# Bias product ahead of the first convolution, its weights spread group by group, six warm-up products for eight, and chunk 1 seeded with the bias

### What does this kernel compute?

```python
# x (128, 64, 1024), c (128, 128), fside (64,)
y = conv1d(x, weight, taps=9, padding=4, groups=4)
y = y + (c @ c_weight.T)[:, :, None] + fside[None, :, None]   # one bias for an image and a channel
base   = y @ base_W.T
logits = y @ gate_W.T                                         # 28 experts, top 2, softmax
h      = (y @ lora_A) * gate * 2.0                            # rank 8 for each expert
out    = x + base + h @ lora_B
```

### What was edited?

The four bias products come ahead of chunk 0 in place of behind it. VectorE repeats the condition weights in four copies of 128 columns, one for each group, and each bias product waits for its own copy. The warm-up has six products in place of eight, and their order of banks is changed so that bank 0 of `ps_y`, which the bias products write, is not among them. Chunk 1 is seeded by ScalarE as chunks 2 and 3 are, so that VectorE adds the bias for chunk 0 alone.

```diff
-UNSEEDED = 2
+UNSEEDED = 1
-WARM_UP = 8
+WARM_UP = 6
...
             def make_bias():
-                pe.wait_ge(cond_repeated, 1)
                 for g in range(GROUPS):
+                    pe.wait_ge(cond_repeated, g + 1)
                     last = nc.tensor.matmul(ps_y[:, 0, g * IMAGES:(g + 1) * IMAGES],
                                             condw_rep[:, g, :, :].rearrange("p t o -> p (t o)"), cond_sb[:, 0:IMAGES],
                                             start=True, stop=True)
...
             for i in range(WARM_UP):
-                last = nc.tensor.matmul((ps_x, ps_y)[i // CONV_BANKS][:, i % CONV_BANKS, :], ones[:, :],
+                last = nc.tensor.matmul((ps_x, ps_y)[i % 2][:, CONV_BANKS - 1 - i // 2, :], ones[:, :],
                                         ones[:, :].unsqueeze(1).to_broadcast([P, BANK // P, P]), start=True, stop=True)
             last.then_inc(warmed, 1)
 
+            make_bias()
             convolve(0)
-            make_bias()
             convolve(1)
...
             nc.scalar.activation(scratch[:, :], ones[:, 0:1].bitcast(F32), ACT.Exp)
 
+            seed_bias(1)
             seed_bias(2)
...
             dve.wait_ge(cond_in, 16)
-            nc.vector.tensor_copy(condw_rep[:, :, :, :], cond_sb[:, IMAGES:IMAGES + CHANNELS].rearrange("p (g o) -> p g o", g=GROUPS)
-                                  .unsqueeze(2).to_broadcast([COND, GROUPS, PH, GC])).then_inc(cond_repeated, 1)
+            for g in range(GROUPS):
+                weights = cond_sb[:, IMAGES + g * GC:IMAGES + (g + 1) * GC]
+                nc.vector.tensor_copy(condw_rep[:, g, :, :], weights.unsqueeze(1).to_broadcast([COND, PH, GC])
+                                      ).then_inc(cond_repeated, 1)
...
             add_bias(0)
             transpose_y(0)
-            add_bias(1)
             transpose_y(1)
```

### Where does the old version spend its time?

The page is one execution under the profiler, slowest core; times in us unless marked ns, Lnnn a source line. Parts: engine busy times, 40 slices in busy tenths (PEclk is TensorE's granted clock), DMA queues, the critical chain, the costliest instruction groups (busy, mean ns, idle before and its releaser), DMA issues.

```text
span 155.2 us, 2904 instructions; the slowest of 8 cores (153.8 to 155.2 us)
## 1 busy us (share of the span) xinstructions
PE 149.7 (96%) x794; PEld 127.1 (82%) x794; DVE 116.0 (75%) x238; ACT 77.1 (50%) x153; POOL 14.2 (9%) x24
## 2 busy tenths in 40 slices
PE   6999969999999999999999999999999999999993
PEld 5656958889899889899888887888888888888892
DVE  0189789999999999999999999998999911111121
ACT  3078599956676786793589859900113400000000
POOL 2120300002020002002041342200000000000000
PEclk9999999999999999999999999999999999999999
DMA  4899999950673004000694564567523111121112
GB/s 108 185 299 293 346 334 341 304 176 15 133 128 77 6 2 68 0 4 0 139 234 68 85 114 78 84 186 241 162 77 135 68 68 68 68 74 68 68 68 68
DMA packets 8783, 19.54 MB, mean 126 GB/s; under 512 B 1104, under 2 KB 1872, under 8 KB 8144
## 3 DMA queue, kind: packets, MB, share of 16 engines
q1 hardware_dynamic: 6896, 16.17, 32.6%
q0 software_dynamic: 1728, 3.15, 13.1%
q10 hardware_dynamic: 144, 0.04, 0.1%
HBM read 15.17 MB, written 4.19 MB: 125 GB/s over the span
## 4 chain that ended last, share of the span: by engine, by line
PE 85%; DMA 7%; SPq 3%; issue 1%; POOL 1%; ACT 1%; DVE 0%; ACTq 0%; DVEq 0%; POOLq 0%
PE ps_y L579 28%; PE ps_x L579 19%; PE ps_y L567 13%; PE ps_y L587 8%; DMA toep_raw<-toep 7%; PE ps_x L587 7%; PE ps_x L545 4%; PE ps_x L530 2%; SPq L380 2%; PE ps_y L656 1%; PE ps_x L514 1%; PE ps_x L644 1%; PE ps_y L644 1%; POOL toep_sum L462 1%; SPq L371 1%
## 5 line engine op out<-in xcount | busy, mean ns | idle before, releaser
L579 PE MATMUL ps_y<-b_hi,a_hi 128*128 128x512 f32 x64 | 25.4, 397 | 0.0
L579 PE MATMUL ps_y<-b_hi,a_lo 128*128 128x512 f32 x64 | 25.1, 392 | 0.0
L579 PE MATMUL ps_y<-b_lo,a_hi 128*128 128x512 f32 x64 | 25.0, 391 | 0.0
L871 ACT ACTIVATE a_hi<-y_raw 128x512 fp32r<-128x512 f32 x20 | 11.9, 630 | 17.4 <-PE ps_y L579 15.1
L579 PE MATMUL ps_x<-b_hi,a_hi 128*128 128x512 f32 x44 | 17.4, 395 | 0.0
L579 PE MATMUL ps_x<-b_hi,a_lo 128*128 128x512 f32 x44 | 17.2, 391 | 0.0
L579 PE MATMUL ps_x<-b_lo,a_hi 128*128 128x512 f32 x44 | 17.2, 390 | 0.0
L466 POOL DMA_DIRECT2D res<-x_rows x12 | 10.5, 877 | 70.3 <-ACT res L809 50.7
L1165 DVE TENSOR_TENSOR res<-ps_y,res 128x512 f32<-128x512 f32 x12 | 8.2, 687 | 10.9 <-PE ps_y L587 10.6
L1103 DVE TENSOR_TENSOR b_lo<-w_raw,b_hi 128x512 fp32r<-128x512 f32 x24 | 15.5, 684 | 0.2 <-ACT b_hi L853 0.2
L853 ACT ACTIVATE b_hi<-w_raw 128x512 fp32r<-128x512 f32 x24 | 13.5, 622 | 2.3 <-PE ps_y L579 2.1
(11 more groups left out here) (125 smaller groups left out, 302.0 us busy)
## 6 DMA issues: line engine op xcount, KB each, us to landing
x_raw<-x_conv SPq DMA_DIRECT2D x16, 260.0 KB, 6.4
w_raw<-w_main SPq DMA_DIRECT2D x4, 1024.0 KB, 13.7
out_rows<-res SPq DMA_DIRECT2D x15, 256.0 KB, 2.0
res<-x_rows POOLq DMA_DIRECT2D x12, 256.0 KB, 4.0
res<-x_rows SPq DMA_DIRECT2D x4, 256.0 KB, 4.3
ws_raw<-w_side SPq DMA_DIRECT2D x2, 504.0 KB, 9.3
lw_raw<-w_lora SPq DMA_DIRECT2D x1, 896.0 KB, 7.2
toep_raw<-toep SPq DMA_DIRECT2D x4, 128.0 KB, 6.1
```

The source lines that it names most:

```text
L579: last = nc.tensor.matmul(bank, a[:, slot, step, :], b[:, matrix % 2, step, :], start=(start and step == 0 and i == 0), stop=(stop and ste ...
L871: nc.scalar.activation(flat(a_hi[:, unit_slot(k), :, :]), unit_raw(k), ACT.Copy).then_inc(a_hi_ready, 1)
```

### What were the times without the change?

| | us |
|---|---|
| time, median of 3 runs | 156.57 (156.13 to 157.04) |
| the profiled execution, its own time | 156.73 |
| its span on core 0, the slowest core | 155.2 |
| spans of cores 1 to 7 | 154.4, 154.3, 154.3, 153.8, 154.3, 154.2, 154.3 |
| TensorE products busy, core 0 | 149.7 (96%) |
| VectorE, ScalarE, GpSimd busy, core 0 | 116.0, 77.1, 14.2 |
| share of the chain that ended last: TensorE, DMA | 85%, 7% |

### What was expected?

TensorE, fed by loads in the first 12 us, was taken as the bound. Chunk 0 0.75 us later, 0.96 us given back: -0.2 to +0.1 us at chunk 1, absorbed by the slowest core's wait, hence 156.6 us, range 155.9 to 157.8 us.

### What happened to the run time?

The kernel now needs 0.68% more time.

| | before | after |
|---|---|---|
| time, median, us | 156.59 (156.13 to 157.04, 11 runs) | 157.83 (157.07 to 158.16, 11 runs) |
| the profiled execution, its own time, us | 156.73 | 158.08 |
| its spans on cores 0 to 7, us | 155.2, 154.4, 154.3, 154.3, 153.8, 154.3, 154.2, 154.3 | 155.8, 155.1, 156.5, 156.3, 155.1, 155.4, 153.9, 155.3 |

The ratio after to before is 1.0068, with a 95% interval of 1.0047 to 1.0089: the change costs about 0.7%.

What follows compares the result with a forecast made beforehand.

Steps and rivals of the forecast that it cites:

- The bias needs 0.96 us in its new place, and moving it gives 0.96 us back later.: Ahead of chunk 0 the bias takes 0.96 us; chunk 1 then follows without bias products between, giving 0.96 us back.
- A short pause, then the bias.: Between warm-up and bias products, TensorE idles about 0.5 us, from near 4.2 us until the first copy near 4.7 us.
- The wait of 1.22 us on the slowest core takes up any shift.: Before 21.07 us TensorE waits 1.22 us behind the last Toeplitz load, which the change doesn't touch; this absorbs earlier shifts.
- The strongest other way: 2.4 GHz may come only after chunks 0 and 1, stretching them 1.5 to 2 us: about 157.8 us; slower had chance 0.32.
- VectorE and ScalarE are off the path.: At chunk 1, the bias addition taken from VectorE and the seed put on ScalarE don't affect the time.

### Why the forecast of no difference was wrong, and how far the other way that it named came true

The kernel got slower by 0.68% (0.47 to 0.89%), 157.83 us for 156.59 us, where 156.6 us was forecast. **The main cause: TensorE's clock reaches its 2.4 GHz level later, on six of eight cores only late in the first convolution chunk or in the second (at about 9.6 to 12.5 us), where before it was up within the first (at about 5.2 to 7.4 us).** On the slowest core the same bias products take 1.86 us in place of 0.96 us, and the 18 passes of chunks 0 to 2 take 8.38 us where a core of the same execution whose clock was up needs 5.46 us; nothing waits in between. That the clock and not the order costs the time was shown by a kernel with the new order, the bias products widened from 16 to 128 columns and eight warm-up products: 156.25 us, 0.9993 of the kernel before (0.9964 to 1.0021). In the other direction, the old order with six warm-up products took 158.84 us. A late core, below, is one whose bias products ran at the low level.

Point by point:

- *The bias needs 0.96 us in its new place, and moving it gives 0.96 us back later.* This is the step that failed, with the term that it put at nothing: that chunks 0 to 2 would run as before. The 0.96 us was read where the clock was already up, behind chunk 0. In the new place the products took 1.86 us on six of eight cores, and the chunks behind them ran slow too. On the slowest core the first product behind chunk 2 started at 14.77 us, 2.41 us later than on that core before: 2.19 us are the chunks, 0.89 us the bias products, and an earlier start gave back 0.67 us. On the two cores whose clock rose in time it started at 11.35 us (core 6, 0.84 us earlier than before) and at 11.76 us (core 1, 0.34 us later, after a wait of 0.22 us for a sum of Toeplitz matrices), so there the change does about what the forecast added up, or better.
- *A short pause, then the bias.* Right in size: 0.5 us forecast, 0.42 to 0.83 us seen.
- *The wait of 1.22 us on the slowest core takes up any shift.* Right in part for that core and wrong for the time. Core 0 lost 2.30 us in the first chunks and 0.6 us at its end, as that wait vanished. But core 2 had no such wait: before the change it stood still only 0.37 us in these chunks, ahead of chunk 0. It lost 2.41 us and ended 2.2 us later, from 154.3 to 156.5 us, and became the slowest. With 0.9 us between the slowest core and this one (155.2 and 154.3 us), a shift of 2.4 us could not be hidden. The forecast looked for the slack of one core where the time is that of whichever core comes last.
- *The strongest other way: the clock rises only after chunks 0 and 1, 1.5 to 2 us are lost, 157.8 us.* This is the mechanism that happened, given as the less likely case, with 0.32 for slower. That the number came out too is in part luck. The clock rose earlier than this case said, during chunk 1 at the latest, and still more was lost, 2.19 us in the chunks and 0.89 us in the bias products, which this case left out; and 1.5 to 2 us less the 1.22 us hidden would have given 156.9 to 157.4 us, not 157.8 us. The time went that high because the core that came last had nothing to hide the loss. The warm-up products themselves say what level they ran at: in the changed kernel they start at 3.24 and 3.67 us, 0.43 us apart, for 512 columns, which is 1.2 GHz; float32r products of the same 128x512 start 0.23 us apart later (at 25.70 and 25.93 us on core 0 before). In the profiles before and after all of them, eight or six, are at the low level, so the trace before shows no margin: there the rise came only within chunk 0. By the Trainium skill ("TensorE: Matmul & The Clock Gate", Part 1, "What's actually happening") 1.2 GHz is the default and activity releases the throttle to 2.4 GHz; the lengths here show exactly these two levels. The Trainium skill gives, on the same page ("Wait — 56ns, not 53.3ns?"), a start-to-start time of 426.7 ns for 512 columns while cold; this trace agrees with its 0.43 us.
- *VectorE and ScalarE are off the path.* Nothing measured contradicts it: the kernel with wide bias products and eight warm-up products has all these moves and the time of the kernel before. No gain from them shows either; they were not run apart.

Which part of the change did it? More than one, and each alone is enough. Six warm-up products in the old order, in the banks of the changed kernel, took 158.84 us (1.0151 of before, 1.0112 to 1.0190), with chunk 0 at 3.75 us on five cores, where the cores before took 2.09 to 3.11 us. The bias products moved first, with eight warm-up products and nothing else changed, took 157.51 to 159.52 us (1.0155, 1.0035 to 1.0276), with two of eight cores late in the trace. In the changed kernel, ten warm-up products ahead of the narrow bias products (16 columns) left no pause, and three of eight cores were late still, at 1.0069 of before (1.0037 to 1.0100). With the wide products, going from six to eight warm-up products moved the time from 157.15 to 156.25 us. The length of the pause does not tell which core is late: in the changed kernel the two timely cores idled 0.45 and 0.81 us, the six late ones 0.42 to 0.83 us.

Since the time is that of the slowest of eight cores, a chance for each core turns into a near certainty for the kernel: core spans over 155.2 us were 4 of 176 before and 56 of 104 after, so that not one of the 13 executions of the changed kernel with a span for each core was without one. This is why the loss is steady, though a single core may well be as fast as before (153.2 us was seen).

What stays open: why one core is late and its neighbour not; how much of the old order's loss with six products the order of banks has, if any; why the kernel with only the bias moved had cores at 157.6 to 158.0 us in two executions that left no trace, and what the copies by group and the seed of chunk 1 are worth by themselves; they were not run apart. The later loads (on the slowest core the load of chunk 6 was issued at 10.40 us, 8.25 us on that core before) follow from the slow chunk 0, and no wait on them shows on that core.

### What carries over to other kernels?

A stretch of small products put early in a kernel is not priced by its length later in the kernel: read the clock level where it goes, and whether what follows still runs at the level that it had. Treat the warm-up, the pause behind it and the first real products as one stretch, and look at all cores of several executions, since a margin that fails on one core in eight sets the time of all. Where small products must come first, widening them with columns nobody reads cost little here (1.21 to 1.24 us in place of 1.04 us, where the clock was up ahead of them) and, with eight warm-up products, gave back the whole loss.

### What did the runs show of the hardware that was not expected?

- Passes of 16 columns behind ten full warm-up products, with no pause, were still followed by a late rise on three of eight cores; with 128 columns and eight warm-up products it was one of eight, and that one had a pause of 0.91 us. Over all executions counted, 8 of 40 and 2 of 72 spans were over 155.2 us. On a late core with ten, TensorE worked from 1.41 us on without a wait, and its passes were at the low level until about 10.8 us.
- The rise differs by core and execution with the same program: in one execution two cores had it before the bias products, the others only late in chunk 0 or in chunk 1. The Trainium skill says of the number of products that run cold ("TensorE: Matmul & The Clock Gate", Part 1, "What's actually happening") that it is "run-variable"; the two cores at 5.46 and 5.47 us beside six at 6.80 to 8.38 us agree.
- The granted clock in the profile's rows does not show this first stretch. For core 2 after, busy times by stretch, with the granted clock after the POOL column:

```profile
4.85:6.55 1.70, 1.70 (x8) 1.70 (x9) 0.26 (x2) 0.00 (x0) 0.45 (x1) 1.00 0.97 148
6.55:14.50 7.95, 7.95 (x18) 4.79 (x19) 2.83 (x5) 3.57 (x8) 0.91 (x2) 1.00 0.97 287
```

It says 1.00 where the bias products take 1.86 us, the length of the low level. At the start of a kernel the level is to be read from the lengths of equal instructions.
